# Sixteen-head attention over all tokens: 64-row tiles for scores and maxima, four heads per unit, weighted values two steps at a time

## The diff under test

- Queries of both heads of a pair lie in one tile without zeros, and a matmul of scores or of maxima takes the 64 rows of its head alone (a 64x128 tile of the array), writing to another bank than the other head's. The zeroing of the query tile and the copies in two halves go away.
- The causal mask is added by two matmuls of 64 rows in place of one of 128.
- A unit is four heads of a chunk. Maxima, transpose, splitting and DMA go by unit (16 of them) instead of by chunk, with the maxima 6 steps ahead of the steps that use them; the maximum is sent in two parts by four small DMAs.
- Weighted values are issued for two steps at once, at every second step; the exponentials have 6 buffers instead of 4.

```diff
...
-EBUF, LAG = 4, 2
+EBUF, LAG = 6, 2
 JOB_BANKS = (0, 1, 7)
-AHEAD, TURN_BEHIND = 14, 3
+RING, LEAD, TURN_BEHIND = 8, 6, 3
...
-        maskq = sb("h_maskq", [P, P], BF16)
-        maskk = sb("h_maskk", [P, P], BF16)
+        halves = sb("h_halves", [P, 2, P], BF16)
+        maskq = sb("h_maskq", [P, 2, P], BF16)
+        maskk = sb("h_maskk", [P, 2, P], BF16)
...
-        QS = sb("h_qs", [P, HP, 2, T], BF16)
+        QS = sb("h_qs", [P, HP, T], BF16)
         KS = sb("h_ks", [P, HP, T], BF16)
         V = sb("h_v", [P, KT, HEADS, VW])
-        NM = sb("h_nm", [P, 2, 2, 2, HEADS])
-        NR = sb("h_nr", [HEADS, 2, FT])
-        NP = sb("h_np", [HEADS, 2, 3, FT], BF16)
+        NM = sb("h_nm", [P, RING, 2, 2, 4])
+        NP = sb("h_np", [4, RING, 2, FT], BF16)
...
                 else:
-                    eng.wait_ge(S0["zeros_done"], 4)
-                    copy(QS[0:64, hp, 0, at], ps[0:64, :])
-                    copy(QS[64:P, hp, 1, at], ps[64:P, :]).then_inc(S[done], 1)
+                    copy(QS[:, hp, at], ps).then_inc(S[done], 1)
...
-            @block.gpsimd
-            def _(pool):
-                for a in range(2):
-                    if a:
-                        pool.wait_ge(S0["zeros_done"], 3)
-                    nc.gpsimd.memset(QS[64 - 64 * a:P - 64 * a, :, a, :].bitcast(F32), 0.0).then_inc(S0["zeros_done"], 1)
...
-        steps = [(cq, hg, kt) for cq in range(CHUNKS) for hg in range(4) for kt in range(last_tile(cq))]
+        units = [(cq, hg) for cq in range(CHUNKS) for hg in range(4)]
+        n_units = len(units)
+        steps = [(u, kt) for u in range(n_units) for kt in range(last_tile(units[u][0]))]
         n_steps = len(steps)
-        first_step = [steps.index((cq, 0, 0)) for cq in range(CHUNKS)] + [n_steps]
-        ends = [n for n in range(n_steps) if steps[n][2] == last_tile(steps[n][0]) - 1]
+        first_step = [steps.index((u, 0)) for u in range(n_units)] + [n_steps]
+        ends = [first_step[u + 1] - 1 for u in range(n_units)]
...
+        def width(cq, qt, k):
+            return min(CH, (FT * cq + P * qt + P if causal else T) - CH * k)
         jobs = []
+        for u, (cq, hg) in enumerate(units):
+            pieces = [(u, qt, k, j, a) for qt in range(2) for k in range(key_pieces(cq)) for j in range(2) for a in range(2)]
+            start = first_step[u - 1] - LEAD if u else -2.0
+            span = first_step[u] - LEAD - start if u else 0.0
+            jobs += [(max(-2.0 + 0.01 * u, start + span * i / len(pieces)), "max", p) for i, p in enumerate(pieces)]
+        jobs.sort(key=lambda job: job[0])
+        for u, (cq, hg) in enumerate(units):
+            last = max(i for i, job in enumerate(jobs) if job[1] == "max" and job[2][0] == u)
+            behind, left = last, TURN_BEHIND
+            while left and behind + 1 < len(jobs):
+                behind += 1
+                left -= jobs[behind][1] == "max"
+            jobs.insert(behind + 1, (jobs[behind][0], "turn", (u,)))
         for cq in range(CHUNKS):
-            pieces = [(cq, qt, k, hp, a) for qt in range(2) for k in range(key_pieces(cq)) for hp in range(HP) for a in range(2)]
-            n0 = first_step[cq - 1] if cq else -1
-            n_in, left = first_step[cq] - n0, len(pieces) - AHEAD
-            for i, p in enumerate(pieces):
-                if cq == 0:
-                    at = -2.0
-                elif i < AHEAD:
-                    at = n0 - 0.9 + 0.01 * i
-                else:
-                    at = n0 + (i - AHEAD) * (n_in - 1) / left
-                jobs.append((at, "max", p))
-            jobs.append((first_step[cq] - 0.9 + 0.01 * TURN_BEHIND - 0.005, "turn", (cq,)))
-            n1 = first_step[cq + 1] + LAG + 1
-            jobs.append((n1, "sums", (cq,)))
-            jobs += [(n1 + 1 + hg, "share", (cq, hg)) for hg in range(4)]
-            jobs.append((n1 + 6, "out", (cq,)))
-        jobs.sort(key=lambda job: job[0])
+            n1 = first_step[4 * cq + 4] + LAG + 2
+            late = [(n1, "sums", (cq,))] + [(n1 + 1 + hg, "share", (cq, hg)) for hg in range(4)] + [(n1 + 6, "out", (cq,))]
+            for job in late:
+                at = sum(other[0] <= job[0] for other in jobs)
+                jobs.insert(at, job)
...
+                def masked(out, a, mask):
+                    rows = slice(64 * a, 64 * a + 64)
+                    for half in range(2):
+                        last = nc.tensor.matmul(out, halves[rows, half, :], mask[rows, half, :], start=False, stop=(half == 1),
+                                                skip_group_check=True)
+                    return last
                 def scores(n):
-                    cq, hg, kt = steps[n]
+                    u, kt = steps[n]
+                    cq, hg = units[u]
                     c0 = first_col(cq, kt)
-                    if n == first_step[cq]:
-                        pe.wait_ge(S["rows_in"], 96 * (cq + 1))
+                    if kt == 0:
+                        pe.wait_ge(S["rows_in"], 64 * (u + 1))
                     if n >= 2:
                         pe.wait_ge(S["exp_done"], n - 1)
                     diag = causal and P * kt >= FT * cq
                     for j in range(2):
+                        hp = 2 * hg + j
                         for a in range(2):
-                            hp, bank = 2 * hg + j, 2 + 2 * (n % 2) + a
-                            last = nc.tensor.matmul(PB[:, bank, FT * j + c0:FT * j + FT], KS[:, hp, P * kt:P * kt + P],
-                                                    QS[:, hp, a, FT * cq + c0:FT * cq + FT], start=True,
+                            rows, bank = slice(64 * a, 64 * a + 64), 2 + 2 * (n % 2) + a
+                            last = nc.tensor.matmul(PB[:, bank, FT * j + c0:FT * j + FT], KS[rows, hp, P * kt:P * kt + P],
+                                                    QS[rows, hp, FT * cq + c0:FT * cq + FT], start=True,
                                                     stop=not diag, skip_group_check=True)
-                            if diag:
-                                last = nc.tensor.matmul(PB[:, bank, FT * j + c0:FT * j + c0 + P], C.identb[:, :], maskk[:, :],
-                                                        start=False, stop=True, skip_group_check=True)
+                        if diag:
+                            for a in range(2):
+                                last = masked(PB[:, 2 + 2 * (n % 2) + a, FT * j + c0:FT * j + c0 + P], a, maskk)
                     last.then_inc(S["st_done"], 1)
                 def weigh(n):
-                    cq, hg, kt = steps[n]
+                    u, kt = steps[n]
+                    cq, hg = units[u]
                     c0 = first_col(cq, kt)
...
-                    if kt == 0 and g:
-                        pe.wait_ge(S["os_done"], g)
+                    if kt == 0 and u:
+                        pe.wait_ge(S["os_done"], u)
                     for j in range(2):
                         for a in range(2):
...
                     if what == "max":
-                        cq, qt, k, hp, a = args
-                        q0 = FT * cq + P * qt
-                        keys = q0 + P if causal else T
-                        k0 = CH * k
-                        w = min(CH, keys - k0)
-                        diag = causal and k0 + w == keys
-                        last = nc.tensor.matmul(ps[:, 0:w], QS[:, hp, a, q0:q0 + P], KS[:, hp, k0:k0 + w],
+                        u, qt, k, j, a = args
+                        cq, hg = units[u]
+                        rows, hp, q0, k0, w = slice(64 * a, 64 * a + 64), 2 * hg + j, FT * cq + P * qt, CH * k, width(cq, qt, k)
+                        diag = causal and k0 + w == q0 + P
+                        last = nc.tensor.matmul(ps[:, 0:w], QS[rows, hp, q0:q0 + P], KS[rows, hp, k0:k0 + w],
                                                 start=True, stop=not diag, skip_group_check=True)
                         if diag:
-                            last = nc.tensor.matmul(ps[:, w - P:w], C.identb[:, :], maskq[:, :], start=False, stop=True,
-                                                    skip_group_check=True)
+                            last = masked(ps[:, w - P:w], a, maskq)
                     elif what == "turn":
-                        if key_pieces(cq) == 2:
-                            pe.wait_ge(S["nm_done"], joined[cq])
+                        u, = args
+                        if key_pieces(units[u][0]) == 2:
+                            pe.wait_ge(S["nm_done"], joined[u])
                         else:
-                            pe.wait_ge(S["job_done"], last_max[cq] + 1)
+                            pe.wait_ge(S["job_done"], last_max[u] + 1)
                         for qt in range(2):
-                            last = nc.tensor.transpose(ps[0:HEADS, P * qt:P * qt + P], NM[:, cq % 2, 0, qt, :], C.ident[:, :])
```

(129 more changed lines are left out.)

1 line of the change is left out of this document (removed).

## The program it belongs to

```python
# x: 1024 tokens x 128 (per sequence); 16 heads of dimension 8
x = x + _L0_attn_a_ref(_layernorm(x), ...)   # causal, rotary      <- changed stage
x = x + _L0_ffn_ref(_layernorm(x), ...)      # 6 layers: window attention + feed-forward
x = x + _L0_attn_b_ref(_layernorm(x), ...)   # all keys, latent    <- changed stage
x = x + _L0_ffn_ref(_layernorm(x), ...)
x = x + _L1_attn_a_ref(_layernorm(x), ...)   # causal, no rotary   <- changed stage
x = x + _L1_ffn_ref(_layernorm(x), ...)      # experts
x = x + _L1_attn_b_ref(_layernorm(x), ...)   # segments
x = x + _L1_ffn_ref(_layernorm(x), ...)

# the core of the three changed stages
scores = jnp.einsum('bhqd,bhkd->bhqk', q, k) / scale
scores = jnp.where(causal, scores, -inf)     # in two of the three
attn = jax.nn.softmax(scores, axis=-1)
out = jnp.einsum('bhqk,bhkd->bhqd', attn, v)
return out @ Wo
```

## Where the time went without the edit

| | before |
|---|---|
| median of 3 runs | 3112.24 us (3110.61 to 3117.23) |
| profiled execution | 3116.98 us |
| span of the slowest core in it (core 1) | 3115.0 us |
| spans of all cores | 3092.8 to 3115.0 us |
| mean granted TensorE clock, core 1 | 0.911 |
| busy: PE / DVE / ACT / POOL | 88% / 68% / 56% / 46% |

### Profiler output for the unedited kernel

One profiled execution on the slowest core, in us unless ns is written; L12 is line 12 of the kernel. 1 busy time (PEld: TensorE's weight loads), 2 busy tenths in 40 slices (PEclk: granted clock), 3 DMA queues, 4 the chain that ended last, 5 costly groups with the idle time before them and its releaser, 6 DMA issues. The chain is left out here.

```text
span 3115.0 us, 95297 instructions; the slowest of 8 cores (3092.8 to 3115.0 us)
## 1 busy us (share of the span) xinstructions
PE 2739.9 (88%) x39408; PEld 1872.6 (60%) x39408; DVE 2104.0 (68%) x3851; ACT 1737.2 (56%) x3109; POOL 1420.6 (46%) x1532
## 2 busy tenths in 40 slices
PE   6987899999999987999879999999999688768985
PEld 2443677777777763233357777777777344336763
DVE  5843788878888844877167887878787476244545
ACT  3345677777777752255557777777776434412221
POOL 1003877777787731000087778777776100103310
PEclk9887999999999986699879999999999899877976
DMA  1002223223232211000032323232222200100000
GB/s 52 2 2 75 81 71 88 80 82 84 79 95 62 70 42 46 1 2 1 34 96 60 96 67 96 74 89 76 83 62 74 86 2 2 70 1 8 1 2 7
DMA packets 88725, 163.48 MB, mean 52 GB/s; under 512 B 21092, under 2 KB 23599, under 8 KB 86888
## 3 DMA queue, kind: packets, MB, share of 16 engines
q1 hardware_dynamic: 88296, 157.40, 17.8%
HBM read 55.84 MB, written 0.52 MB: 18 GB/s over the span
## 5 line engine op out<-in xcount | busy, mean ns | idle before, releaser
L712 POOL TENSOR_TENSOR f_t<-f_t 128x512 f32<-128x512 f32 x384 | 489.3, 1275 | 267.0 <-DVE f_t L579 252.5
L1356 ACT ACTIVATE h_e<-banks 128x1024 f32<-128x1024 f32 (+1 forms) x288 | 281.2, 977 | 324.0 <-PE banks L1258 236.4
L576 DVE TENSOR_TENSOR f_t<-banks,f_lt 128x512 f32<-128x512 f32 x384 | 262.5, 684 | 260.9 <-POOL f_lt L697 249.6
L726 POOL TENSOR_TENSOR f_qn<-f_t,f_rn 128x512 f32<-128x512 f32 x384 | 401.2, 1045 | 16.1
L1373 DVE TENSOR_REDUCE h_nm<-banks 128x1 f32<-128x512 f32 (+3 forms) x640 | 358.4, 604 | 64.5 <-PE banks L1296 40.5
L442 ACT ACTIVATE f_sq<-banks 128x512 f32<-128x512 f32 x384 | 227.2, 592 | 178.8 <-PE banks L282 177.4
L301 PE MATMUL banks<-c_ident,f_qn 128*128 128x128 f32 x1536 | 252.8, 288 | 31.9 <-ACT f_pt L472 15.4
L114 POOL MEMSET f_xh<- 128x1 f32 x2 | 0.2, 104 | 596.7 <-POOLq L38 596.7
L1296 PE MATMUL banks<-h_ks,h_qs 128*128 128x512 bf16 (+3 forms) x640 | 243.7, 400 | 27.7 <-DVE h_nm L1373 13.8
L579 DVE TENSOR_TENSOR f_t<-banks,f_lt 128x512 f32<-128x512 f32 x384 | 261.5, 681 | 0.0
L588 DVE TENSOR_REDUCE f_ns<-f_sq 128x8 f32<-128x512 f32 x384 | 251.9, 656 | 0.0
(11 more groups left out here) (256 smaller groups left out, 5865.8 us busy)
## 6 DMA issues: line engine op xcount, KB each, us to landing
f_v<-f_vt SPq DMA_DIRECT2D x576, 128.0 KB, 2.4
f_v<-f_vt SPq DMA_DIRECT2D x384, 64.0 KB, 2.0
f_wraw<-in_f_wa SPq DMA_DIRECT2D x60, 256.0 KB, 3.2
f_w<-in_f_w SPq DMA_DIRECT2D x12, 533.0 KB, 4.4
f_wo<-in_f_wo SPq DMA_DIRECT2D x12, 512.0 KB, 5.3
h_stack<-in_h_stack SPq DMA_DIRECT2D x3, 1536.0 KB, 10.0
f_k<-in_f_wa SPq DMA_DIRECT2D x2, 1536.0 KB, 7.1
h_tab<-in_h_tab SPq DMA_DIRECT2D x2, 1024.0 KB, 7.0
```

The source lines that it names most:

```text
L576: nc.vector.tensor_tensor(T1[:, n % 2, :].rearrange("p (h d) -> p h d", d=DH), src, table(2 * kind), ALU.mult).then_inc(S["rot_done"], 1)
L712: nc.gpsimd.tensor_tensor(T3[:, n % 3, :], T1[:, n % 2, :], T2[:, n % 2, :], ALU.add).then_inc(S["t3_done"], 1)
L726: nc.gpsimd.tensor_tensor(QN[:, m % 2, :].rearrange("p (h d) -> p h d", d=DH), T3[:, m % 3, :].rearrange("p (h d) -> p h d", d=DH), RN[:, ...
L1356: nc.scalar.activation(E[:, n % EBUF, :, :, c0:FT], ps[:, :, :, c0:FT], ACT.Exp, scale=scale).then_inc(S["exp_done"], 1)
```

## Measured

Run time went down by 3.5%.

The changed kernel takes 3005.4 us (3005.3 to 3005.4 in three executions) against 3112.2 us before. The ratio is 0.9653, with a 95% interval of 0.9631 to 0.9675: 3.5% faster, or 107 us. Executions in which one die ran over 1% longer at a lower clock are left out throughout; that leaves one execution for the experiment without masks and two for the one with doubled matmuls, and their times are given without an interval.

The account below looks back on a forecast made before the run. VectorE was to become the bound: 420 + 30 us, starts, tails and friction make about 550 us, saving about 140 us in the stages and 10 ahead; less clock loss, 3112 - 137 = 2975 us, 8 in 10 between 2920 and 3045.

Parts of the forecast that it names:

- The start: Stage over all keys: maxima ahead of the first step shrink from 48 us to about 17 us.
- The causal starts: Starts of the two causal softmax stages: each shrinks by some 10 us.
- The wait ahead of a chunk: Waits for the rows of a new chunk, 6.4 us at 203 us, get hidden by six steps of lead.
- The work ahead of the stages: Ahead of the three softmax stages: about 10 us go, as query copies no longer go in halves.
- VectorE as the bound: Three softmax stages: VectorE replaces TensorE's queue as bound, with about 10 us more work per stage from 16 transposes.
- a tenth of friction: Three softmax stages: a tenth added to VectorE's work, starts and tails in the sum of about 550 us.
- The prediction's sum for the stages: Three softmax stages: VectorE's 420 + 30 us, starts and tails of 15 to 25 us each, a tenth of friction: about 550 us.
- The 64-row tiles: Softmax steps: two heads' scores and maxima run side by side in row tiles, saving 0.2 us of a step's 0.6.
- The clock: Softmax stages: TensorE's clock, granted 0.51 where it only feeds VectorE, loses part of the gain, from 150 to 137 us.
- The way it was held to end slower: Row tiles don't overlap, doubled masks and 48 transposes load TensorE's low-clock queue: 3130 us; chance of slower 0.04.

## Review

### Why the prediction was right in direction and 30 us too optimistic

Forecast were 2975 us, in a range of 2920 to 3045 us; measured are 3005 us. The gain was put at 137 us and is 107 us. About 20 of the missing 30 us are missing in the stages (140 us forecast, less 13 us for the clock; 108 us measured) and about 5 us ahead of them.

**The main cause of the gain is the pipeline by units of four heads.** Before, all maxima of a chunk had to be reduced, transposed and sent before its first step. ScalarE stood idle for 47.4 us at the start of the stage over all keys and for 9.7, 10.1 and 7.3 us at the later chunks; after, for 16.3 us and never again for more than 3.7 us. With units and paired values but 128-row matmuls kept, the kernel took 3020 us (ratio 0.967, 0.957 to 0.977), 92 of the 107 us; in the three stages, as medians of the cores, that is 96 of 102 us. With the 64-row tiles alone it took 3069 us (0.983, 0.972 to 0.993), 43 us. The two overlap: together they give 107 us and not 135 us.

**The start: right over all keys, too large in the causal stages.** The prediction let the 48 us ahead of the first step over all keys shrink to about 17 us; the first exponential starts 17.2 us after the first reduction. The causal starts were to shrink by some 10 us each. They went from 18.6 to 14.0 and 14.2 us (medians of the cores), by less than 5 us.

**The wait ahead of a chunk: right, and too small.** The prediction took the 6.4 us in which TensorE waited for the rows at 203 us. ScalarE's gap there was 8.4 us, since the transpose, the splitting and the first scores belong to it too. Over all keys the three gaps are 27.1 us.

**The work ahead of the stages: too large.** The undivided query copies were to save 10 us in all. The first reduction of the first stage comes at 63.4 us, before at 65.2 us (medians of the cores), and the stretches ahead of the other two stages are 0.8 and 2.3 us shorter: 5 us in all, and less for certain, as these two stretches vary by 6 to 8 us over the cores.

**VectorE as the bound: right in the steady stretches over all keys, wrong for the causal stages.** The prediction let VectorE's own work set the time of all three stages, with 10 us more of it per stage, some 20 us for start and tail, and a tenth of friction. Windows of 10 us over all keys in the kernel after, in a steady stretch and at the end of a chunk:

```profile
1323.00:1333.00 10.00, 9.26 (x106) 3.76 (x101) 9.91 (x18) 7.47 (x9) 0.00 (x0) 1.00 0.01 2
1343.00:1353.00 10.00, 8.16 (x64) 3.54 (x64) 7.60 (x13) 3.83 (x6) 0.00 (x0) 0.86 0.00 0
1353.00:1363.00 10.00, 10.00 (x61) 3.76 (x60) 5.60 (x10) 3.71 (x4) 0.00 (x0) 0.50 0.01 2
```

In the first VectorE (third busy time) is busy for 9.91 of 10 us at full clock. In the other two the sums, the reciprocal and the shares of a finished chunk go through TensorE's queue. They wait for VectorE and VectorE for them, TensorE's clock falls to 0.50, and after that TensorE, busy all the time, is what VectorE waits for. The prediction's sum for the stages was 550 us; measured are 580 us, and all of the excess is in the causal stages. By the terms of the forecast (VectorE's 117 us, 10 more, 20 for start and tail, and a tenth) one of them would take 162 us; they take 177 and 172 us. The one over all keys takes 231 us, and those terms give 238 us. In the first causal stage VectorE is busy for 122 us, where 127 us were forecast, and idle for 55 us, where 35 us were forecast. So the term that was mis-sized is VectorE's waiting in the causal stages. Most of it stands ahead of the reciprocals, the shares and the outputs at the ends of the chunks, which wait for TensorE: 22.1, 4.7 and 8.0 us, 35 of the 55 us.

```profile
L1395 DVE RECIPROCAL h_rd<-banks 16x256 f32<-16x256 f32 x4 | 7.0, 1746 | 22.1 <-PE banks L1316 22.1
L1398 DVE TENSOR_TENSOR h_on<-h_os,banks 128x256 f32<-128x256 f32 x16 | 6.7, 416 | 4.7 <-PE banks L1322 4.7
L1402 DVE SCALAR_TENSOR_TENSOR x<-banks,h_cols,x 128x256 f32<-128x256 f32 x4 | 1.9, 484 | 8.0 <-PE banks L1328 8.0
```

When the reductions read only half of their columns, VectorE lost 34 us in a causal stage and the stage 9 to 12 us. VectorE is a part of the bound there, not all of it.

The Trainium skill, page "TensorEngine Tiling (Array Packing)", section "PSUM Bottleneck", says that tiling speeds up the matmuls and leaves the emptying of PSUM where it was. The 9.91 us of VectorE in 10 us agree with it.

**The 64-row tiles: the saving on TensorE is there, and more than half of it is given back.** The prediction gave them 0.2 us of a step. A maximum of one head runs beside scores, in the same 0.60 us that four scores of 128 rows take alone. The scores of two heads overlap each other too where no maxima are left, at the end of the stage: eight of them in 0.61 us.

```profile
1326.20 0.39 PE L1299 MATMUL banks<-h_ks,h_qs 64*128 64x512 bf16 x1
1326.20 0.60 PE L1264 MATMUL banks<-h_qs,h_ks 64*128 64x256 bf16 x4
1426.68 0.61 PE L1264 MATMUL banks<-h_qs,h_ks 64*128 64x256 bf16 x8
```

What this is worth in time is seen over whole units. First the new pipeline with 128-row matmuls kept (its core 0): one steady unit of eight steps, and the 16 steps in which the last work of a finished chunk is done between the steps of the next:

```profile
1270.10:1281.93 11.83, 11.45 (x113) 6.15 (x114) 10.86 (x20) 8.03 (x9) 0.00 (x0) 1.00 0.01 2
1348.21:1379.00 30.79, 29.14 (x249) 15.48 (x252) 25.48 (x45) 16.48 (x19) 0.00 (x0) 1.00 0.01 1
```

The same of the kernel after, both on core 0, and then the same 16 steps on core 6:

```profile
1256.57:1267.41 10.84, 10.10 (x117) 4.17 (x114) 10.75 (x20) 8.03 (x9) 0.00 (x0) 1.00 0.01 2
1330.61:1358.76 28.15, 25.95 (x255) 11.64 (x252) 24.98 (x45) 16.49 (x19) 0.00 (x0) 1.00 0.01 1
1339.69:1373.25 33.56, 31.36 (x255) 13.46 (x252) 25.44 (x45) 16.49 (x19) 0.00 (x0) 0.80 0.01 1
```

At full clock the tiles save 1.0 us in a unit, 0.12 us of a step and not 0.2 us, as VectorE is now busy for 10.75 of the 10.84 us. They save 2.6 us at the end of a chunk. Over seven steady units and three such ends that would be some 15 us, by estimate. The stage is only 7 us shorter than with 128-row matmuls (231 against 238 us), and the causal ones gain nothing together. The granted clock tells why: with 128-row matmuls it is 0.95 to 0.98 in the stages and with the tiles 0.87 to 0.88, on the slowest cores. Where it falls, the end of a chunk takes 33.6 us instead of 28.2 us, with the same instructions.

**The clock: named, and by an estimate put too low.** The prediction named the clock as the price and took off 13 us for it (from 150 to 137 us). The cores of one execution show what it costs in a causal stage, since they run the same instructions. The first stage and its second chunk, on core 0 and on core 2 after:

```profile
62.40:232.20 169.80, 149.64 (x1788) 81.89 (x1784) 121.56 (x256) 77.78 (x97) 0.00 (x0) 0.92 0.01 2
90.37:124.08 33.71, 30.20 (x386) 16.85 (x381) 27.41 (x58) 15.59 (x21) 0.00 (x0) 1.00 0.01 2
64.50:242.70 178.20, 158.19 (x1787) 85.30 (x1783) 122.57 (x256) 77.73 (x97) 0.00 (x0) 0.86 0.01 2
92.91:130.51 37.60, 34.30 (x386) 18.19 (x381) 27.78 (x58) 15.59 (x21) 0.00 (x0) 0.86 0.01 2
```

VectorE has 1 us more work on core 2, and the stage takes 8.4 us longer at the lower clock. Over the eight cores both causal stages take about 1.3 us longer for each hundredth that the clock falls, from 0.92 down to 0.86. Carried on to 0.97, the clock with 128-row matmuls, that would be 163 us, about the 162 us of the forecast's terms. So the lower clock may be all of the causal excess, 14 and 9 us. With the 8 us lost over all keys (15 against 7 us) it took some 30 us, where the prediction had 13 us. This is an estimate beyond the measured clocks, and no run held the tiles at 0.97.

That the clock gives back what is added to TensorE's work, and takes what is saved, was seen from both sides. Without the 512 mask matmuls of each causal stage the clock fell to 0.82 and 0.79 and the kernel took 3005 us, the same. With each matmul of the maxima done twice the clock rose to 0.91 and 0.95 on the slowest core, and 640 more matmuls cost 24 us in the stages: 38 ns each, where one costs 90 ns in a steady stretch at full clock.

The Trainium skill, page "TensorE: Matmul & The Clock Gate", section "Part 1: The HAM clock gate", says that "the default state is throttled, and activity releases the throttle". The runs agree: less work in the same stretch came with a lower clock, more work with a higher one.

**The way it was held to end slower** was that the row tiles do not overlap and the clock is low in most of the stages. They do overlap, by the rows shown above, and the clock was low in a fifth to a quarter of the stages (means of 0.87 to 0.90 of levels 0.50 and 1.00).

**Why the spans of the cores spread.** Before they lay within 22 us, after within 46 us. The last part of the program, which the change does not touch, took 383 us on core 5 and 414 us on core 6 (before: 413 to 415 us on every core). Windows of the segment attention after, on core 5 and then on core 6:

```profile
2750.00:2850.00 100.00, 94.75 (x1337) 75.83 (x1335) 57.33 (x127) 29.30 (x58) 35.79 (x37) 1.00 0.01 2
2765.00:2865.00 100.00, 95.69 (x1056) 75.73 (x1052) 49.69 (x105) 24.57 (x48) 32.20 (x32) 0.82 0.01 1
```

The first ran at a clock of 1.00, the second at a mean of 0.82. What sets the clock there was not tested. The metric is the slowest core, so this luck of some cores counts for nothing.

### What to carry to other kernels

Look first at the idle time of the engine that should run through: here four gaps, of 47, 10, 10 and 7 us, told more than any share of busy time, and cutting the preparing work into units as small as the consumer's closed three of them and left 16 us of the first. Work taken off TensorE is not time gained where TensorE then waits more, as the lower clock can take it back; so read the granted clock of the stretch beside every ablation, and compare the same steps on cores that had different clocks. Where VectorE is busy for 9.9 of 10 us, less VectorE work is what helps: letting its reductions read half of the columns, as an experiment, took another 53 us off.

### What the runs showed of the hardware that was not expected

- Removing matmuls left the time where it was and moved the clock: the causal stages without masks ran at a median of 0.82 and 0.79 instead of 0.87 and 0.90, in 173 and 178 us instead of 177 and 172 us.
- 640 added matmuls of up to 512 columns cost 38 ns each in the stages, though each cost 90 ns in steady stretches at full clock.
- The same 16 steps with the same instructions took 28.2 us at a clock of 1.00 on one core and 33.6 us at 0.80 on another, in one execution.
- 128-row matmuls, half of whose rows meet zeros, held the clock at 0.95 to 0.98 in the same pipeline in which 64-row tiles had 0.87 to 0.90.
- The same unchanged stretch ran at a granted clock of 1.00 on one core and a mean of 0.82 on another in the same execution, and its part of the program took 383 us against 414 us.
